# Two sparse-graph layers on one core: the first 28 neighbour gathers taken from the input itself and normalised in their ring, the sorting words made inside the step loop, the zero fill of the sums in pieces, 14 steps gathered by SyncE

## The chip, the cores and the metric

One core of a Trainium2 chip runs the whole kernel. The metric is the device time of that core in microseconds; lower is better. Each number below is of one execution or the median of several; a difference under about 0.2% (4.6 us) can't be told from none for this kernel.

## The reference, cut to what matters

```python
h = x_hat @ H                    # x_hat = layernorm(x), 6250 x 256; H is 256 x 256, made of gnn_weight
out = segment_sum(edge_weight[:, None] * h[src], dst)     # 100000 edges, sorted by dst
x = x + tanh(batchnorm(out))
y = layernorm(x)                 # then an attention layer over 131072 other edges, unsorted (edge_index),
x = x + moe(y)                   # whose softmax scores pick 2 of 4 experts for each node
```

The first layer sums weighted rows of the normalised x over sorted edges; the product with H comes after the sum. The second layer needs its edges sorted by destination (the kernel does that itself), a gather of one node row per edge, a running softmax over each node's edges, and dense experts over all nodes.

## The kernel before

**Start.** SyncE loads the edge lists and the 6250 rows of x in 7 chunks (L553). VectorE takes the moments of each chunk (L1093, L1096), ScalarE normalises it in place (L811), and SyncE stores it to the scratch tensor x1_d (L558, shown as x_d in the profile). PE transposes the edge lists so that each column holds the 128 sources of one step (L1645), and VectorE copies them to step_src (L1114).

**The step loop.** The 100000 edges are 782 steps of 128 edges. A step needs 128 rows of x1_d in SBUF; PE multiplies them with a weighted one-hot matrix (4 matmul records a step, L1770) and VectorE adds the product to the accumulator (L1311) and builds a later one-hot (L1161). The rows come in two ways. 771 steps are gathered by GpSimd (POOL in the profile), one indirect DMA each (L751), into a ring of 32 slots; before a group of 8 it waits until the slots are free. The 11 steps of the list BY_SP (96, 160, ... 736) are gathered by SyncE (SP), row by row: 8 loads of 16 indices (L593) and 128 DMAs of 1 KB (L596) into one buffer called spare. SyncE may begin the rows of a step only when PE is done with the SyncE step before, since there is one spare (the wait of L591, which the profile books at L593). SyncE's queue is in program order: chunk stores, parameters, zero fill of adst_d (L576), a second load of x for the residual (L583, L584), then these rows.

**Woven into the loop.** The other layer's edges are sorted by VectorE, one piece after each step from step S0 = 2 on (L1209), with the partition crossings through PE and ScalarE; a histogram by ScalarE (L828, L829) and PE (L1675), one batch each 11 steps; blocks of the product with H by PE (L1707). The sort ends with the piece after step 725. Its words are made before the loop on VectorE (L1169 to L1179).

**After the loop.** SyncE, once its last row is issued, fills sums_d with 12 MB of zeros (L598), stores the sorted words (L602), and reads them back shifted, in 128 DMAs (L607). VectorE meanwhile has the batchnorm, the residual and the second layernorm of 49 tiles (L1382, L1387), and among those takes the words at L1334. POOL scatters one value per node (L762, 49 times, as the table groups are ready), gathers one row (L767), and then starts 784 gathers for the second layer (L777), about 1.25 us apart, which the rest of the kernel waits for.

Of the kernel before, what the change touches and what calls it, by code (L numbers as in the profile page):

```python
# [22 lines left out]
P = 128  # L23
# [41 lines left out]
def gnn_moe(nc, x, src, dst, edge_weight, gnn_w, gnn_gamma, gnn_beta, w_gat, att_src, att_dst, b_gat,  # L65
# [16 lines left out]
    RG, RS, OS = 8, 32, 14  # L82
    RB = RS // RG
    assert REST > 0 and GS + HS <= ROWB * P
# [15 lines left out]
    BY_SP = [k for k in range(P // 2, GS) if k % (P // 2) == P // 4]  # L100
# [16 lines left out]
    GR = 8  # L117
    HT = 16
# [34 lines left out]
    PAUSE, S0 = 8, 2  # L153
# [30 lines left out]
    HSTEP = 11  # L184

    def step_hist(h):

        return HSTEP * (h + 1) + 4

    COUNTED = step_hist(HB - 1) + 8  # L190
    assert COUNTED + 8 < GS and step_up(PB) < GS

    ctx = ExitStack()
    with ctx:
# [20 lines left out]
        winf = regC[0:1, 3 * D:3 * D + ROWB * P]  # L215
        uabs = regC[:, 8 * D:8 * D + ROWB * P]
        uew = regC[:, 12 * D:12 * D + ROWB * P]
        at = RS * D + OS * WN + NT * 6
        xt = regC[:, at:at + 2 * KD * P].rearrange("p (a k n) -> p a k n", a=2, k=KD)
        assert at + 2 * KD * P <= RC  # L220
        w1s = regC[:, 0:NE * KD * FF].rearrange("p (e k f) -> p e k f", e=NE, k=KD)
# [45 lines left out]
        assert D + 2 * ROWB * P <= HT * P  # L267
        hh = olf[:, 0:MF * TB].rearrange("p (m t) -> p m t", m=MF)
# [29 lines left out]
        mv1 = sb("mv1", [P, NT, 2])  # L298
        sd1 = sb("sd1", [P, NT])
        rs1 = sb("rs1", [P, NT])  # L300
        nb1 = sb("nb1", [P, NT])
# [87 lines left out]
        def grown(h):  # L389

            r = h % GR
            before = max(0, min(2, GP - GL * RG - 2 * r))
            return s_grow[r], (h // GR + 1) * (16 * HT) + 16 * before

# [56 lines left out]

        def slot(s):

            return bank[s % SB][:, 0:KD * WN]
# [36 lines left out]
        s_row = [sem(f"s_row{g}") for g in range(RB)]  # L491
# [36 lines left out]
        def every(ap, n):  # L528

            return ap.unsqueeze(1).to_broadcast([ap.shape[0], n, ap.shape[1]])  # L530

# [4 lines left out]
        def _(sp):  # L536
# [51 lines left out]
            for j, k in enumerate(BY_SP):  # L588
# [68 lines left out]
            sp.wait_ge(s_adz, 16 * 3)  # L657
# [59 lines left out]
        def _(pool):  # L717
# [14 lines left out]

            pool.wait_ge(s_uns, 1)
            uns = pool.value_load(unsorted[0:1, 0:1], min_val=0, max_val=1)
            with pool.If(uns > 0):
                pool.wait_ge(s_x1d, 16 * LOADS)
                pool.wait_ge(s_idx, 1)
                with pool.Fori(0, GS) as k:
                    pool.wait_ge(s_uidx, k + 1)
                    pool.sem_inc(s_begun, 1)  # L740
                    pool.indirect_dma_start(rows[:, 0, :], None, x1_d,
                                            bass.IndirectOffsetOnAxis(ap=idxr[:, 0, 0:1], axis=0)).then_inc(s_urow, 16)
                pool.wait_ge(s_uprod, 1 + GS * CB)
# [3 lines left out]
            for i, k in enumerate(BY_POOL):  # L747
                g = i // RG
                if i % RG == 0 and g >= RB:
                    pool.wait_ge(s_step, BY_POOL[i - RS + RG - 1] + 1)  # L750
                pool.indirect_dma_start(rows[:, i % RS, :], None, x1_d,  # L751
                                        bass.IndirectOffsetOnAxis(ap=step_src[:, k:k + 1], axis=0)
                                        ).then_inc(landing(i)[0], 16)
# [3 lines left out]
            pool.wait_ge(s_adz, 16 * 3)  # L757
# [41 lines left out]
        def _(act):  # L799
# [3 lines left out]
            for c in range(LOADS + 1):  # L803
                if c < LOADS:
                    part = slice(c * LN, (c + 1) * LN)
                    act.wait_ge(s_mv1, c + 1)
                    act.activation(sd1[:, part], mv1[:, part, 1], ACT.Sqrt, bias=eps[:, :], scale=1.0).then_inc(s_sd1, 1)
                if c:
                    act.wait_ge(s_rs1, c)
                    for n in range((c - 1) * LN, c * LN):  # L810
                        ins = act.activation(xa[:, n, :], xa[:, n, :], ACT.Identity, bias=nb1[:, n:n + 1], scale=rs1[:, n:n + 1])  # L811
                    ins.then_inc(s_x1, 1)
# [59 lines left out]

            blocks = {ready(b) + ACT_BLOCK: b for b in woven}
            for k in range(GS):
                if k in blocks:
# [7 lines left out]
                if k % HSTEP == 0 and k // HSTEP < HB:  # L883
                    histogram(k // HSTEP)
# [162 lines left out]
        def _(dve):  # L1047
# [30 lines left out]
            for p in sorted({k % P for k in BY_SP}):  # L1078
                v.mark(dve.tensor_copy(row_indices(p), esf[p:p + 1, :, :].rearrange("p c e -> p (c e)")))
# [5 lines left out]
            dve.sem_inc(s_dl, 1)  # L1085
            v(dve.tensor_scalar(etmp, edf, 0.0, float(WN - 1), ALU.max, ALU.min))
# [12 lines left out]
            def norms(c):  # L1099
                part = slice(c * LN, (c + 1) * LN)  # L1100
# [10 lines left out]
            for b in range(2):  # L1111
                dve.wait_ge(s_tr, 1)
                w = min(4 * P, ROWB * P - b * 4 * P)
                ins = dve.tensor_copy(step_src[:, b * 4 * P:b * 4 * P + w], bank[1 + b][:, 0:w])  # L1114
            ins.then_inc(s_idx, 1)
# [9 lines left out]
            dve.tensor_copy(unsorted[:, :], disorder[:, :]).then_inc(s_uns, 1)  # L1125

# [37 lines left out]
            for k in range(OS):  # L1164
                weighted(k)

            dve.wait_ge(s_gat, 32)
            s0, s1 = srt[0][:, :].bitcast(i32), srt[1][:, :].bitcast(i32)
            v.mark(dve.tensor_scalar(sint[:, :], sint[:, :], float(N - 1), 0.0, ALU.min, ALU.max))  # L1169
            v(dve.tensor_scalar(srt[0][:, :], kint[:, :], 0.0, 2.0**33, ALU.is_lt, ALU.mult))  # L1170
            v(dve.tensor_tensor(srt[0][:, :], srt[0][:, :], kint[:, :], ALU.add))
            v(dve.tensor_scalar(kint[:, :], srt[0][:, :], float(N), 2.0**17, ALU.min, ALU.add))
            v.mark(dve.tensor_single_scalar(s1, kint[:, :], P - 1, ALU.bitwise_and))
            v(dve.tensor_single_scalar(s0, kint[:, :], 13, ALU.logical_shift_left))
            v(dve.tensor_tensor(s0, s0, sint[:, :], ALU.bitwise_or))
            v.mark(dve.tensor_scalar(lof, s1, -1.0, 0.5, ALU.mult, ALU.add))
            v(dve.tensor_scalar(srt[0][:, :], srt[0][:, :], sgf[:, 0:1], None, ALU.mult))
            v(dve.tensor_single_scalar(s1, kint[:, :], 7, ALU.arith_shift_right))
            v(dve.tensor_scalar(hif, s1, -1.0, 2.0**10 + 0.5, ALU.mult, ALU.add))  # L1179
            dve.sem_inc(s_lof, 1)  # L1180
            dve.wait_ge(s_par, 16 * 16)

            for k in range(KD):
                for q in range(2):
                    v(dve.tensor_tensor(wt[:, :], wg[:, k, 0:HE], attb[:, q, :], ALU.mult))
                    v(dve.tensor_reduce(wg[:, k, HE + q * H:HE + (q + 1) * H], wt[:, :].rearrange("p (h e) -> p h e", h=H),
                                        AX.X, ALU.add))
            dve.sem_inc(s_wg, 1)
# [114 lines left out]
            sorter = sorting()  # L1303
            blocks = {ready(b) + DVE_BLOCK: b for b in woven}
            for k in range(GS):
# [7 lines left out]
                if k + OS < GS:  # L1313
                    weighted(k + OS)
                if k >= S0:
# [323 lines left out]
        def _(pe):  # L1639

            pe.wait_ge(s_dl, 1)
            pe.wait_ge(s_cst, 2)
            for q, of in enumerate((esf, edf, eww)):
                for c in range(ROWB):
# [10 lines left out]
            with pe.If(uns > 0):  # L1655
# [3 lines left out]
                with pe.Fori(0, GS) as k:  # L1659
                    pe.wait_ge(s_urow, (k + 1) * 16)  # L1660
                    for g in range(CB):
                        t = min(WW, NT - g * WW)
                        pe.wait_ge(s_usel, k * CB + (g + 2))
                        for m in range(KD):
                            ins = pe.matmul(bank[m][:, 0:t * P], rows[:, 0, m * P:(m + 1) * P],
# [72 lines left out]
            for k in range(GS):  # L1738
# [12 lines left out]
                if (k - 4) % HSTEP == 0 and 0 < (k - 4) // HSTEP <= HB:  # L1751
                    histogram((k - 4) // HSTEP - 1)
# [8 lines left out]
                else:  # L1761
# [3 lines left out]
                    if first:  # L1765
# [126 lines left out]
```

## Time and profile before

| what | us |
|---|---|
| median of 3 runs | 2296.04 (2293.29 to 2296.51) |
| the profiled execution, its own time | 2291.44 |
| its span | 2289.6 |
| POOL busy, of the span | 1611.2 (70%) |
| PE busy, of the span | 1850.5 (81%) |
| VectorE / ScalarE busy | 1030.8 / 1049.2 |
| granted TensorE clock, mean | 0.738 |

Read it by stages. Until about 53 us there is the normalisation; from there to about 1054 us the step loop; to 1156 us the node stage; to 2146 us the second gather beside the experts; then the end. POOL is the engine that has no pause in the two long stages. SP and SPq stand for SyncE, whose DMA issues are not counted as busy.

### The profile page before, as it was taken

Reading aid. Unit: us, or ns where it says so; the run is one execution under the profiler, and the core shown is the slowest. Engines: PE = TensorE matmul, PEld = TensorE weight load, DVE = VectorE, ACT = ScalarE, POOL = GpSimd, SP = SyncE. Lnnn points to the kernel's source line nnn. Section 1 sums busy time; section 2 is a strip of 40 time slices with the busy share of each in tenths; the row PEclk is TensorE's granted clock in tenths of the full one; section 3 lists DMA queues with packets and bytes.
Section 4 is the critical chain, followed back from the end, with each engine's and each line's share of the span. In section 5 each row is a group of like instructions: output and inputs, shape, how many; then the busy total and the mean of one; then the engine's idle time right before and its main releaser. Section 6 shows DMA issues by size and latency. Waiting matters only on the chain.

```text
span 2289.6 us, 37208 instructions
## 1 busy us (share of the span) xinstructions
PE 1850.5 (81%) x8979; PEld 1549.7 (68%) x8979; DVE 1030.8 (45%) x3863; ACT 1049.2 (46%) x3308; POOL 1611.2 (70%) x1672
## 2 busy tenths in 40 slices
PE   1588888887888778777899999999998999981048
PEld 0578878777887777766757777777776666761037
DVE  7667665566565665664800223222313122131347
ACT  6765666767667666304162333333333223320036
POOL 1777777777777777773577777777777777777470
PEclk7555555655656555555579999999999998996569
DMA  8933333333333333391612122122122212124486
GB/s 271 253 106 104 105 105 107 104 105 104 104 104 106 103 105 105 107 313 60 199 45 47 35 60 60 35 60 60 35 60 48 48 35 60 35 61 137 170 260 211
DMA packets 171835, 242.40 MB, mean 106 GB/s; under 512 B 43562, under 2 KB 128697, under 8 KB 171524
## 3 DMA queue, kind: packets, MB, share of 16 engines
q0 software_dynamic: 65328, 111.54, 20.7%
q1 hardware_dynamic: 106324, 128.96, 16.8%
q14 instruction: 134, 1.10, 0.2%
q8 instruction: 49, 0.80, 0.1%
HBM read 166.83 MB, written 73.54 MB: 105 GB/s over the span
## 4 chain that ended last, share of the span: by engine, by line
POOL 59%; issue 20%; PE 9%; DMA 4%; DVE 3%; ACT 3%; SPq 2%; POOLq 0%; DVEq 0%; ACTq 0%
POOL grow L777 33%; POOL regC L751 24%; PE bank L1770 4%; PE bank L1865 2%; POOL adst_d L762 2%; DMA srt_d<-srt 2%; SPq L607 2%; DMA regC<-x_d,regE 1%; ACT regA L811 1%; PE bank L1707 1%; ACT ol L828 1%; PE bank L1681 1%; PE bank L1863 1%; ACT ohf L829 0%; POOL grow L794 0%
## 5 line engine op out<-in xcount | busy, mean ns | idle before, releaser
L751 POOL DMA_INDIRECT regC<-x_d,regE x771 | 757.8, 983 | 284.3 <-issue 229.8
L777 POOL DMA_INDIRECT grow<-node_d,srt x784 | 751.2, 958 | 238.9 <-issue 238.6
L1770 PE MATMUL bank<-regC 128*128 128x64 f32 x3084 | 652.1, 392 | 168.8 <-DMA regC<-x_d,regE 146.3
L1770 PEld LDWEIGHTS bank<-regC 128*128 128x128 f32 x3084 | 621.8, 303 | 191.9 <-DMA regC<-x_d,regE 163.2
L828 ACT ACTIVATE ol<-iof,sint 128x128 bf16<-128x128 f32 x1024 | 400.2, 391 | 50.1 <-PE bank L1675 43.2
L1817 PE MATMUL bank<-regB,regC 128*128 (+2 forms) x1600 | 385.1, 393 | 34.2 <-ACT ol L942 33.7
L1311 DVE TENSOR_TENSOR regB<-regB,bank 128x128 f32 x782 | 224.7, 287 | 373.6 <-PE bank L1770 351.9
L942 ACT ACTIVATE ol<-bank,b1s 128x256 f32<-128x256 f32 (+1 forms) x400 | 176.5, 475 | 469.8 <-PE bank L1828 461.7
L1827 PE MATMUL bank<-regC,ol 128*128 128x256 f32 x1568 | 386.1, 390 | 0.5 <-ACT ol L942 0.5
L1817 PEld LDWEIGHTS bank<-regB,regC 128*128 128x128 f32 x1600 | 298.5, 195 | 113.0 <-ACT ol L942 42.7
L1827 PEld LDWEIGHTS bank<-regC,ol 128*128 128x128 f32 x1568 | 293.4, 193 | 71.2 <-issue 31.9
L829 ACT ACTIVATE ohf<-iohi,kint 128x50 bf16<-128x50 f32 x1024 | 333.6, 326 | 0.0
L1209 DVE TENSOR_TENSOR srt<-srt 128x256 f32<-128x256 f32 x612 | 257.2, 420 | 0.0
L1161 DVE TENSOR_SCALAR regC<-iof,regE 128x64 f32<-128x64 f32 x782 | 253.1, 325 | 4.6 <-issue 4.2
L1455 DVE COPY regA<-grow 128x384 f32<-128x384 f32 x50 | 32.0, 640 | 405.8 <-DMA grow<-node_d,srt 402.5
L1469 DVE TENSOR_TENSOR ohf<-regA,ol 128x512 f32<-128x512 f32 x25 | 17.4, 696 | 316.4 <-ACT ol L971 316.4
L1828 PE MATMUL bank<-regC,ones 1*128 1x256 f32 x392 | 136.0, 426 | 0.0
L1828 PEld LDWEIGHTS bank<-regC,ones 1*128 1x128 f32 x392 | 57.3, 182 | 65.1 <-issue 65.1
L848 ACT ACTIVATE regB<-bank 128x512 f32<-128x512 f32 (+2 forms) x26 | 13.5, 570 | 163.3 <-PE bank L1707 163.3
L762 POOL DMA_INDIRECT adst_d<-tab,sidx x49 | 48.4, 988 | 51.6 <-DVE tab L1401 37.2
L1852 PE MATMUL bank<-ident,cin 128*20 128x128 f32 x4 | 1.0, 412 | 93.1 <-DVEq L1505 93.1
L970 ACT ACTIVATE ol<-ol 128x128 f32<-128x128 f32 x32 | 9.9, 309 | 142.0 <-DVEq L1466 130.7
(343 smaller groups left out, 1606.5 us busy)
## 6 DMA issues: line engine op xcount, KB each, us to landing
y_d<-regA SPq DMA_DIRECT2D x49, 512.0 KB, 3.4
grow<-x_d SPq DMA_DIRECT2D x1408, 1.0 KB
x_d<-regA SPq DMA_DIRECT2D x14, 896.0 KB, 4.1
grow<-node_d,srt POOLq DMA_INDIRECT x784, 2.4
regC<-x_d,regE POOLq DMA_INDIRECT x771, 3.6
sums_d<-zero SPq DMA_DIRECT2D x1, 12288.0 KB
sums_d<-regA SPq DMA_DIRECT2D x32, 384.0 KB, 3.5
regB<-y_d SPq DMA_DIRECT2D x24, 512.0 KB, 4.1
```

The lines of the kernel that those rows point to most:

```text
L751: pool.indirect_dma_start(rows[:, i % RS, :], None, x1_d, bass.IndirectOffsetOnAxis(ap=step_src[:, k:k + 1], axis=0)).then_inc(landing(i)[ ...
L777: pool.indirect_dma_start(gslot(h)[:, t, :], None, node_d, bass.IndirectOffsetOnAxis(ap=srcu[:, h * HT + t:h * HT + t + 1], axis=0)).then_ ...
L828: act.activation(ol[:, h % 2, t, :], iof[:, :], ACT.Sign, bias=lof[:, c:c + 1], scale=1.0)
L829: ins = act.activation(oh[:, h % 2, t, :], iohi[:, :], ACT.Sign, bias=hif[:, c:c + 1], scale=1.0)
L942: act.activation(hh[:, m, 0:T], bank[m][:, 0:T], ACT.Gelu, bias=b1s[:, e, m:m + 1], scale=1.0).then_inc(s_hh, 1)
L1161: return dve.tensor_scalar(onehot[:, k % OS, :], iof[:, 0:WN], stcol[:, 1, k:k + 1], stcol[:, 2, k:k + 1], ALU.is_equal, ALU.mult).then_in ...
L1209: dve.tensor_tensor(out[at], x[at], y[at], op).then_inc(s_so, 1)
L1311: dve.tensor_tensor(acc[:, :, bass.ds(w, WN)], acc[:, :, bass.ds(w, WN)], slot(k).rearrange("p (k n) -> p k n", k=KD), ALU.add).then_inc(s ...
L1770: ins = pe.matmul(slot(k)[:, m * WN:(m + 1) * WN], given[:, m * P:(m + 1) * P], onehot[:, k % OS, :], start=True, stop=True)
L1817: ins = pe.matmul(bank[m][:, 0:T], w1s[:, e, k, m * P:(m + 1) * P], x3T[:, k, bass.ds(i * TB, T)], start=k == 0, stop=k == KD - 1)
L1827: pe.matmul(bank[4 + a][:, 0:D], hh[:, k, a * P:(a + 1) * P], w2s[:, e, k, :], start=k == 0, stop=False)
L1828: ins = pe.matmul(bank[4 + a][:, 0:D], ones[0:1, 0:P], b2s[0:1, e, :], start=False, stop=True)
```

## The change

- EARLY = 28: the gathers of steps 0 to 27 read x, not x1_d, as soon as the indices are there; VectorE takes the moments of the rows in the ring (row_stats) and ScalarE normalises them there, four steps at a time. PE waits for that instead of the landing. The other POOL gathers read x1_d as before, after all its chunks are stored.
- Groups of the ring are 4 slots, not 8 (RG).
- BY_SP is every 52nd step from 60 to 736: 14 steps, 128 rows each. POOL has 768: 28 early and 740 others.
- The 12 MB of zeros leave SyncE's queue; ScalarE issues them as 8 DMAs at steps 100, 170, ... 590.
- The sorting words are made by VectorE in the loop, one operation a step from step 4; the sort starts at step 18 (ends after step 741); the histogram starts at step 22 with a batch each 10 steps.
- The transposed sources are copied to step_src before the moments of x.

```diff
-    RG, RS, OS = 8, 32, 14
+    RG, RS, OS = 4, 32, 14
+    EARLY = 28
-    BY_SP = [k for k in range(P // 2, GS) if k % (P // 2) == P // 4]
+    BY_SP = list(range(60, 740, 52))
-    PAUSE, S0 = 8, 2
+    PAUSE, P0, S0 = 8, 4, 18
-    HSTEP = 11
+    HSTEP, H0 = 10, 22
+        PIECES = 8
+        zero_steps = {100 + 70 * i: i for i in range(PIECES)}
@@ SyncE
-            sp.dma_start(sums_d[0:E2, :].rearrange("(p t) w -> p (t w)", p=P).rearrange("p (q z) -> p q z", z=P),
-                         every(zero[:, 0:P], RUN * W // P)).then_inc(s_adz, 16)
@@ GpSimd
+            def row_gather(i, table):
+                k = BY_POOL[i]
+                pool.indirect_dma_start(rows[:, i % RS, :], None, table,
+                                        bass.IndirectOffsetOnAxis(ap=step_src[:, k:k + 1], axis=0)
+                                        ).then_inc(landing(i)[0], 16)
+            pool.wait_ge(s_idx, 1)
+            for i in range(EARLY):
+                row_gather(i, x)
...
-            for i, k in enumerate(BY_POOL):
+            for i in range(EARLY, GP):
                 g = i // RG
                 if i % RG == 0 and g >= RB:
                     pool.wait_ge(s_step, BY_POOL[i - RS + RG - 1] + 1)
+                row_gather(i, x1_d)
@@ ScalarE
+                    for n in range(part.start, part.stop):
+                        row = xa[:, n, :] if n < NT else rows[:, n - NT, :]
+                        ins = act.activation(row, row, ACT.Identity, bias=nb1[:, n:n + 1], scale=rs1[:, n:n + 1])
...
+            def zero_sums(i):
+                q = RUN * W // P // PIECES
+                act.dma_start(sums_d[0:E2, :].rearrange("(p t) w -> p (t w)", p=P).rearrange("p (q z) -> p q z", z=P)[:, i * q:(i + 1) * q, :],
+                              every(zero[:, 0:P], q)).then_inc(s_adz, 16)
@@ VectorE
+            def row_stats(g):
+                rows_in, landed, first = landing(g * RG)
+                dve.wait_ge(rows_in, landed)
+                for i in range(g * RG, (g + 1) * RG):
+                    ins = dve.bn_stats(st1[:, i, :], rows[:, i, :])
+                v(ins)
+                for i in range(g * RG, (g + 1) * RG):
+                    ins = dve.bn_aggr(mv1[:, NT + i, :], st1[:, i, :])
+                ins.then_inc(s_mv1, 1)
...
+                if k % RG == 0 and k // RG + 3 < EG:
+                    row_stats(k // RG + 3)
+                if k % RG == 0 and k // RG + 2 < EG:
+                    norms(LOADS + k // RG + 2)
+                if k >= P0:
+                    next(edge_words, None)
@@ TensorE
-                    if first:
+                    if i < EARLY:
+                        pe.wait_ge(s_x1, LOADS + i // RG + 1)
+                    elif first:
                         pe.wait_ge(rows_in, landed)
```

Where the first SyncE step stands on PE: before, behind 96 steps (the rows ahead of the one with grow, two instructions a step).

```order
L1770 MATMUL bank<-regC 128x64 x30
L1675 MATMUL bank<-ohf,ol 128x50 x16
L1770 MATMUL bank<-regC 128x64 x22
...
L1727 MATMUL bank<-ident,regA 128x128 x2
L1770 MATMUL bank<-regC 128x64 x2
L1770 MATMUL bank<-regC,grow 128x64 x2
L1770 MATMUL bank<-regC 128x64 x4
```

And in the changed kernel, where grow in the row's inputs is again the spare of SyncE:

```order
L1840 MATMUL bank<-regC 128x64 x72
L1743 MATMUL bank<-ohf,ol 128x50 x16
L1840 MATMUL bank<-regC 128x64 x8
L1783 MATMUL bank<-wg,ones 128x24 x2
L1840 MATMUL bank<-regC 128x64 x12
L1743 MATMUL bank<-ohf,ol 128x50 x16
L1840 MATMUL bank<-regC 128x64 x20
L1743 MATMUL bank<-ohf,ol 128x50 x16
L1840 MATMUL bank<-regC 128x64 x8
L1840 MATMUL bank<-regC,grow 128x64 x2
```

The first step that needs SyncE's rows has moved from behind 96 steps to behind 60 (120 instructions), and the histogram's first batch behind 36.

SyncE's queue in the changed kernel, from the zero fill of adst_d to its first rows (L598 and L599 are the second load of x, L608 the first 16 indices, L611 a row):

```order
L591 DMA adst_d<-zero 3712x1x148
L592 DMA sums_d<-sinkrow 1x24
L598 DMA regA<-in_x_dram 128x7x256 x6
L598 DMA regA<-in_x_dram 128x6x256
L599 DMA regA<-in_x_dram 106x256
L608 TENSOR_LOAD grow
L610 ISA
L611 DMA grow<-x_d 1x256
```

Nothing has moved here: the rows of SyncE stand behind the second load of x, as they did.

## Rows read from the trace of the kernel before

**Rows 1.** The page, costliest groups: line, engine, count, busy us, mean ns, idle before.

```profile
L751 POOL DMA_INDIRECT regC<-x_d,regE x771 | 757.8, 983 | 284.3 <-issue 229.8
L777 POOL DMA_INDIRECT grow<-node_d,srt x784 | 751.2, 958 | 238.9 <-issue 238.6
```

**Rows 2.** Timeline, POOL, both ends of its gathers in the loop: start, length.

```profile
52.77 1.11 POOL L751 DMA_INDIRECT regC<-x_d,regE  x1 [49.68 <-DMA x_d<-regA]
...
1044.32 0.95 POOL L751 DMA_INDIRECT regC<-x_d,regE  x1 [0.31 <-issue]
```

**Rows 3.** Timeline, VectorE, three accumulations near the loop's end.

```profile
1047.71 0.29 DVE L1311 TENSOR_TENSOR regB<-regB,bank 128x128 f32 x1 [0.20 <-DVE regB L1311]
...
1052.62 0.29 DVE L1311 TENSOR_TENSOR regB<-regB,bank 128x128 f32 x1 [0.57 <-PE bank L1770]
1053.47 0.29 DVE L1311 TENSOR_TENSOR regB<-regB,bank 128x128 f32 x1 [0.56 <-PE bank L1770]
```

**Rows 4.** Timeline, SyncE's queue, the second load of x.

```profile
65.90 26.55 SPq L583 DMA_DIRECT2D regA<-in_x_dram  x7
92.49 1.71 SPq L584 DMA_DIRECT2D regA<-in_x_dram  x1
```

**Rows 5.** L593 and L596 in windows of SyncE's 1st, 2nd and last step: first and last start.

```profile
L596 SPq DMA_DIRECT2D grow<-x_d x128: 224/225/2156, 95.8 to 160.8; - x128
...
L593 SPq TENSOR_LOAD <-grow x8: 1133/1230/1284, 189.1 to 245.6; - x8
L596 SPq DMA_DIRECT2D grow<-x_d x128: 224/225/260, 190.4 to 253.6; - x128
...
L593 SPq TENSOR_LOAD <-grow x8: 1130/1232/1399, 918.1 to 974.8; - x8
L596 SPq DMA_DIRECT2D grow<-x_d x131: 224/225/260, 900.1 to 982.5; - x131
```

**Rows 6.** Waits of SyncE's queue between 90 and 990 us.

```profile
SPq L593 <- PE bank L1770: 181.2, 10, 28.0
```

**Rows 7.** Timeline, PE, the matmuls of SyncE's first step.

```profile
187.97 1.06 PE L1770 MATMUL bank<-regC,grow 128*128 128x64 f32 x4
```

**Rows 8.** Chain of waits: three landings, of a chunk store, a word row, a scattered row.

```profile
47.57 4.92 DMA x_d<-regA
...
1089.23 1.34 DMA srt<-srt_d
...
2172.05 2.15 DMA sums_d<-arow,fidx
```

**Rows 9.** Timeline, SyncE's queue: store of the words, first of the 128 reads.

```profile
996.89 32.86 SPq L602 DMA_DIRECT2D srt_d<-srt  x1
...
1036.38 0.74 SPq L607 DMA_DIRECT2D srt<-srt_d  x2
```

**Rows 10.** Timeline, VectorE's wait for the words, then POOL's first gather of the second layer.

```profile
1090.60 0.69 DVE L1334 TENSOR_SCALAR kint<-srt 128x1024 int32<-128x1024 int32 x1 [12.22 <-DMA srt<-srt_d]
...
1156.45 0.96 POOL L777 DMA_INDIRECT grow<-node_d,srt  x1 [0.30 <-issue]
```

**Rows 11.** Windows: length, busy PE, PEld, DVE, ACT, POOL, granted clock, DMA share, GB/s.

```profile
80.00:85.00 5.00, 5.00 (x25) 5.00 (x25) 4.96 (x19) 5.00 (x21) 3.78 (x5) 0.50 1.08 348
200.00:400.00 200.00, 175.93 (x1005) 166.11 (x1005) 128.46 (x462) 126.56 (x472) 152.45 (x157) 0.55 0.37 105
```

**Rows 12.** Timeline: edge offsets, moments and scaling of a chunk, step sources, a block.

```profile
12.19 1.09 DVE L1084 TENSOR_TENSOR ol<-ol,wv 128x896 f32<-128x896 f32 x1
...
22.29 2.38 DVE L1093 BATCH_NORM_STATS2 regC<-regA 128x6 f32<-128x256 f32 x7
22.41 3.55 ACT L811 ACTIVATE regA<-regA,nb,rs 128x256 f32<-128x256 f32 x7
...
41.02 1.15 DVE L1114 CAST regE<-bank 128x512 uint32<-128x512 f32 x2
...
1038.33 3.83 PE L1707 MATMUL bank<-regB,grow 128*128 128x384 f32 x8
```

More of the change, by code:

```diff
@@ L104, in gnn_moe @@
     GL = GP // RG - 1
-    assert GP - GL * RG <= 2 * 8
+    PAIRS = 4
+    assert GP - GL * RG <= 2 * PAIRS and BY_POOL[0:EARLY] == list(range(EARLY))
     def landing(i):
@@ L110, in landing @@
             g = i // RG
-            return s_row[g % RB], 16 * (RG * (g // RB) + RG), i % RG == 0
+            return s_grow[g % RB], 16 * (RG * (g // RB) + RG), i % RG == 0
         pair = (i - GL * RG) // 2
-        return s_grow[pair], 16 * min(2, GP - GL * RG - 2 * pair), (i - GL * RG) % 2 == 0
+        return s_row[pair], 16 * min(2, GP - GL * RG - 2 * pair), (i - GL * RG) % 2 == 0
     E2 = edge_index.shape[1]
@@ L117, in gnn_moe @@
     GR = 8
+    assert RB == GR
     HT = 16
@@ L183, in gnn_moe @@
     PE_UP, PE_DOWN = 4, 3
-    HSTEP = 11
+    HSTEP, H0 = 10, 22
     def step_hist(h):
-        return HSTEP * (h + 1) + 4
+        return H0 + HSTEP * (h + 1) + 4
     COUNTED = step_hist(HB - 1) + 8
+    assert all(k % P for k in BY_SP)
     assert COUNTED + 8 < GS and step_up(PB) < GS
@@ L267, in gnn_moe @@
         assert D + 2 * ROWB * P <= HT * P
+        winf = olf[0:1, D:D + ROWB * P]
+        uabs, uew = [srt[i][:, 0:ROWB * P] for i in range(2)]
         hh = olf[:, 0:MF * TB].rearrange("p (m t) -> p m t", m=MF)
@@ L296, in gnn_moe @@
         sinkrow = sb("sinkrow", [1, W])
[L298 to L301, printed above, removed]
+        mv1 = sb("mv1", [P, NT + EARLY, 2])
+        sd1 = sb("sd1", [P, NT + EARLY])
+        rs1 = sb("rs1", [P, NT + EARLY])
+        nb1 = sb("nb1", [P, NT + EARLY])
         gam = sb("gam", [P, KD])
@@ L391, in grown @@
             r = h % GR
-            before = max(0, min(2, GP - GL * RG - 2 * r))
+            before = RG * len(range(r, GL, RB))
             return s_grow[r], (h // GR + 1) * (16 * HT) + 16 * before
@@ L490, in gnn_moe @@
         s_idx, s_oh, s_hist, s_sel, s_step, s_acc = [sem(n) for n in ("s_idx", "s_oh", "s_hist", "s_sel", "s_step", "s_acc")]
-        s_row = [sem(f"s_row{g}") for g in range(RB)]
+        s_row = [sem(f"s_row{g}") for g in range(PAIRS)]
         s_sprow = sem("s_sprow")
@@ L530, in every, with normed @@
             return ap.unsqueeze(1).to_broadcast([ap.shape[0], n, ap.shape[1]])
+        def normed(c):
+            if c < LOADS:
+                return slice(c * LN, (c + 1) * LN)
+            return slice(NT + (c - LOADS) * RG, NT + (c - LOADS + 1) * RG)
         block = ctx.enter_context(nc.Block())
@@ L740, in _ @@
                     pool.sem_inc(s_begun, 1)
-                    pool.indirect_dma_start(rows[:, 0, :], None, x1_d,
+                    pool.indirect_dma_start(urow, None, x1_d,
                                             bass.IndirectOffsetOnAxis(ap=idxr[:, 0, 0:1], axis=0)).then_inc(s_urow, 16)
@@ L750, in _ @@
                     pool.wait_ge(s_step, BY_POOL[i - RS + RG - 1] + 1)
-                pool.indirect_dma_start(rows[:, i % RS, :], None, x1_d,
-                                        bass.IndirectOffsetOnAxis(ap=step_src[:, k:k + 1], axis=0)
-                                        ).then_inc(landing(i)[0], 16)
+                row_gather(i, x1_d)
             pool.wait_ge(s_gnn, 1)
             pool.iota(icol, pattern=[[1, RUN]], base=0, channel_multiplier=0).then_inc(s_icol, 1)
-            pool.wait_ge(s_adz, 16 * 3)
+            pool.wait_ge(s_adz, 16 * (2 + PIECES))
             pool.wait_ge(s_seidx, 1)
@@ L802, in _ @@
             act.activation(regB[:, :].rearrange("p (q z) -> p q z", z=P), every(zero[:, 0:P], NT * D // P), ACT.Copy).then_inc(s_zacc, 1)
-            for c in range(LOADS + 1):
-                if c < LOADS:
-                    part = slice(c * LN, (c + 1) * LN)
+            for c in range(LOADS + EG + 1):
+                if c < LOADS + EG:
                     act.wait_ge(s_mv1, c + 1)
-                    act.activation(sd1[:, part], mv1[:, part, 1], ACT.Sqrt, bias=eps[:, :], scale=1.0).then_inc(s_sd1, 1)
+                    act.activation(sd1[:, normed(c)], mv1[:, normed(c), 1], ACT.Sqrt, bias=eps[:, :], scale=1.0).then_inc(s_sd1, 1)
                 if c:
                     act.wait_ge(s_rs1, c)
-                    for n in range((c - 1) * LN, c * LN):
-                        ins = act.activation(xa[:, n, :], xa[:, n, :], ACT.Identity, bias=nb1[:, n:n + 1], scale=rs1[:, n:n + 1])
+                    part = normed(c - 1)
+                    for n in range(part.start, part.stop):
+                        row = xa[:, n, :] if n < NT else rows[:, n - NT, :]
+                        ins = act.activation(row, row, ACT.Identity, bias=nb1[:, n:n + 1], scale=rs1[:, n:n + 1])
                     ins.then_inc(s_x1, 1)
@@ L882, in _ @@
                     products_copy(tiles[k - XP - 2] // LN)
-                if k % HSTEP == 0 and k // HSTEP < HB:
-                    histogram(k // HSTEP)
+                if (k - H0) % HSTEP == 0 and 0 <= (k - H0) // HSTEP < HB:
+                    histogram((k - H0) // HSTEP)
                 if k in up:
@@ L1077, in _ @@
             v(dve.tensor_copy(edf, edi))
-            for p in sorted({k % P for k in BY_SP}):
-                v.mark(dve.tensor_copy(row_indices(p), esf[p:p + 1, :, :].rearrange("p c e -> p (c e)")))
+            dve.sem_inc(s_dl, 1)
+            v.mark(dve.tensor_copy(growf[:, FREE:FREE + ROWB * P].bitcast(u32), esf.rearrange("p c e -> p (c e)")))
             v.wait()
@@ L1085, in _ @@
             dve.sem_inc(s_dl, 1)
+            for b in range(2):
+                dve.wait_ge(s_tr, 1)
+                w = min(4 * P, ROWB * P - b * 4 * P)
+                ins = dve.tensor_copy(step_src[:, b * 4 * P:b * 4 * P + w], bank[1 + b][:, 0:w])
+            ins.then_inc(s_idx, 1)
             v(dve.tensor_scalar(etmp, edf, 0.0, float(WN - 1), ALU.max, ALU.min))
@@ L1108, in _ @@
                     norms(c - 1)
-            norms(LOADS - 1)
[L1111 to L1115, printed above, removed]
+            def row_stats(g):
+                rows_in, landed, first = landing(g * RG)
+                dve.wait_ge(rows_in, landed)
+                if g == 0:
+                    dve.wait_ge(s_mv1, LOADS)
+                for i in range(g * RG, (g + 1) * RG):
[4 more added lines that the diff above has]
+                ins.then_inc(s_mv1, 1)
+            row_stats(0)
+            row_stats(1)
+            norms(LOADS - 1)
             for q in range(1, 3):
@@ L1125, in _ @@
             dve.tensor_copy(unsorted[:, :], disorder[:, :]).then_inc(s_uns, 1)
+            norms(LOADS)
             dve.wait_ge(s_uns, 1)
@@ L1180, in _ @@
[L1180 to L1188, printed above, removed]
+            row_stats(2)
+            norms(LOADS + 1)
@@ new lines, in edges @@
+            def edges():
+                dve.wait_ge(s_gat, 32)
+                s0, s1 = srt[0][:, :].bitcast(i32), srt[1][:, :].bitcast(i32)
+                v.mark(dve.tensor_scalar(sint[:, :], sint[:, :], float(N - 1), 0.0, ALU.min, ALU.max))
+                yield
+                v(dve.tensor_scalar(srt[0][:, :], kint[:, :], 0.0, 2.0**33, ALU.is_lt, ALU.mult))
+                yield
+                v(dve.tensor_tensor(srt[0][:, :], srt[0][:, :], kint[:, :], ALU.add))
+                yield
+                v(dve.tensor_scalar(kint[:, :], srt[0][:, :], float(N), 2.0**17, ALU.min, ALU.add))
+                yield
+                v.mark(dve.tensor_single_scalar(s1, kint[:, :], P - 1, ALU.bitwise_and))
+                yield
+                v(dve.tensor_single_scalar(s0, kint[:, :], 13, ALU.logical_shift_left))
+                yield
+                v(dve.tensor_tensor(s0, s0, sint[:, :], ALU.bitwise_or))
+                yield
+                v.mark(dve.tensor_scalar(lof, s1, -1.0, 0.5, ALU.mult, ALU.add))
+                yield
+                v(dve.tensor_scalar(srt[0][:, :], srt[0][:, :], sgf[:, 0:1], None, ALU.mult))
+                yield
+                v(dve.tensor_single_scalar(s1, kint[:, :], 7, ALU.arith_shift_right))
+                yield
+                v(dve.tensor_scalar(hif, s1, -1.0, 2.0**10 + 0.5, ALU.mult, ALU.add))
+                dve.sem_inc(s_lof, 1)
+                yield
+                dve.wait_ge(s_par, 16 * 16)
+                for k in range(KD):
+                    for q in range(2):
+                        v(dve.tensor_tensor(wt[:, :], wg[:, k, 0:HE], attb[:, q, :], ALU.mult))
+                        v(dve.tensor_reduce(wg[:, k, HE + q * H:HE + (q + 1) * H], wt[:, :].rearrange("p (h e) -> p h e", h=H),
+                                            AX.X, ALU.add))
+                dve.sem_inc(s_wg, 1)
@@ L1301, in gnn_stats @@
                 ins.then_inc(s_bn, 1)
-            sorter = sorting()
+            edge_words, sorter = edges(), sorting()
             blocks = {ready(b) + DVE_BLOCK: b for b in woven}
@@ L1664, in _ @@
                         for m in range(KD):
-                            ins = pe.matmul(bank[m][:, 0:t * P], rows[:, 0, m * P:(m + 1) * P],
+                            ins = pe.matmul(bank[m][:, 0:t * P], urow[:, m * P:(m + 1) * P],
                                             wide[:, 0:t, :].rearrange("p a b -> p (a b)"), start=True, stop=True)
@@ L1750, in _ @@
                     turned(buf_down(down[k]))
-                if (k - 4) % HSTEP == 0 and 0 < (k - 4) // HSTEP <= HB:
-                    histogram((k - 4) // HSTEP - 1)
+                if (k - H0 - 4) % HSTEP == 0 and 0 < (k - H0 - 4) // HSTEP <= HB:
+                    histogram((k - H0 - 4) // HSTEP - 1)
                 if k == COUNTED + 3:
```

27 lines of the change are left out of this document (8 added, 19 removed).

## The prediction

> **What bounds the kernel now.** I read the costliest groups first. POOL issues 771 gathers in the step loop and 784 in the second layer, and its idle time in both is nearly all "issue", its own pace [rows 1]. Then the timeline of POOL: the first gather starts at 52.77, when the last chunk of x1_d has landed, and the last ends at 1044.32 + 0.95 = 1045.3 [rows 2]. That is 992.5 us for 771, 1.287 each, with no pause: POOL's count sets the loop, which ends 8.5 us later at 1053.8 [rows 3].
>
> Then the queue that runs beside it. SyncE gathers 11 steps. One costs it 64.7 us: its first load of indices starts at 189.1, its last DMA at 253.6 and takes 0.2; the last step of all has 918.1 to 982.7, 64.6 [rows 5]. It may start only when PE has finished the SyncE step before: PE is done with step 96 at 187.97 + 1.06 = 189.03, and the load starts at 189.1 [rows 5, 7]. Steps 64 apart last 63 x 1.287 = 81.1 us, so SyncE waits 181.2 us in 10 waits [rows 6] and binds nobody. Its first step starts at 94.3, 1.4 us of index load ahead of the first DMA at 95.8 [rows 5], since the second load of x holds the queue to 94.2 [rows 4].
>
> After the loop, VectorE waits 12.2 us for the sorted words, and POOL starts the 784 gathers at 1156.45 [rows 10]. Without that wait it would be 1156.45 - 12.2 - 1053.8 = **90.5 us after the loop's end**; and it is 1156.45 - 1090.6 = **65.9 us after the words**. From there on the change touches nothing on the path (POOL's pace again [rows 1]), so the start of these gathers carries straight to the end.
>
> **The change on POOL alone.** The indices are ready at about 14.4 instead of 42.2: VectorE has the offsets at 13.3, and two copies of 1.15 us together follow [rows 12]. 28 gathers of 1.29 us then end near 50.5, inside the time in which POOL stood still. They bring 28 x 128 KB = 3.7 MB, at the loop's 105 GB/s, beside the stores of the chunks, 0.9 MB for each 3.6 us of ScalarE [rows 12], 250 GB/s; together that is slightly over the 348 of a saturated stretch [rows 11], so I let the last chunk store land 2 us later than its 4.92 us [rows 8], at 54.8 (bounds 0 and 5 us). From 54.8, 740 gathers x 1.287 = 952 end at 1007, and the loop at 1015.6: **38 us less**. The zeros leave SyncE's queue, where they stood ahead of the store of the words, which took 32.9 us to issue [rows 9], so the words would be in time, and the start of the 784 gathers would come to 1015.6 + 90.5 = 1106, 50 us earlier. That needs SyncE to keep up.
>
> **SyncE does not.** Its first step is now 60, not 96. PE would reach it at about 54.8 + 32 x 1.287 = 96. SyncE starts it at 94.3 as before plus 1 us for what is ahead of it (bounds 0 and 3): the second load of x is still in front. Issue 66.7 us (94.3 to 161.0, the first step of before [rows 5]), landing of the last row 1.3 (a 4 KB row of words took 1.34 [rows 8]; bounds 1.0 and the 2.15 of a scattered row), the step on PE 1.1 [rows 7]: done at **164.4**. The ring lets POOL run 28 to 31 steps past it, to about 136, and there it stands for some 30 us; the head start is gone. PE, VectorE and the sort stand too, for nearly 70 us.
>
> Each of the 13 others needs 64.6 + 1.3 + 1.1 = **67.0 us** from step to step. POOL needs 51 x 1.287 = 65.6 for the same stretch and PE, busy 175.93 us in 155 steps (200 us over 1.287), 1.13 x 52 = 59 [rows 11]. So the SyncE chain is the slowest of the three throughout: step 736 is done at 164.4 + 13 x 67.0 = 1035.4.
>
> The zero fill is now 8 DMAs of 1.5 MB from ScalarE. No row shows two such queues. Below: nothing. Above: SyncE's first step, issued into the backlog of the second load of x, took 66.7 against 64.6, 2.1 us more [rows 5], for some 10 us of backlog; eight times that is 17. A piece is 1.5 MB at about 243 GB/s (348 less the gathers' 105), 6 us. I take half a microsecond each, **4 us**, since the backlog of before stood in SyncE's own queue and this one does not: step 736 at 1039.4.
>
> The tail: 45 more steps. POOL's last 16 gathers (21 us) are shorter than PE's 45 x 0.85 us [rows 3] = 38.3, and a block of the product with H adds 3.8 [rows 12]: the loop ends at **1081.5**, 27.7 us later than before. Gathers of the second layer: 1081.5 + 90.5 = **1172.0**. The words: the sort now ends with step 741, 5 x 0.85 + 0.3 later, 1044.0; the store lands in 4 (between a word row's 1.34 and a chunk store's 4.92 [rows 8]), 0.9 to the first read by my estimate, 1036.38 to 1090.6 = 54.2 for the reads [rows 9, 10]: 1103.1, + 65.9 = 1169.0. The two paths nearly tie; the later counts, and VectorE's 12.2 us of waiting are paid back in it.
>
> Costs put at nothing: the moments and scales of 28 rows (VectorE 2.38 / 7 = 0.34 us a row for the first pass, ScalarE 3.55 / 7 = 0.5 [rows 12]: some 10 and 14 us for 28 rows) and the sorting words in the loop lie in the nearly 70 us in which both wait for step 60; without that cover they would be paid in full ahead of the first steps. POOL's wait for a group of 4 instead of 8 is never last.
>
> **Sum.** 1172.0 - 1156.45 = **+15.6** on the profiled execution's 2291.4, that is 2307; the median stands 4.6 above that execution, so **2311**.
>
> A page against the trace: the landing term goes by 1.34 us, a row that this trace has. The Trainium skill ("DMA: Bandwidth & Descriptors", section "Anatomy of one DMA") puts a fixed cost of about 2.0 us on a DMA, most of it the receipt of the last write. By that the estimate would be 14 x 0.7 = 9 us more, 2320.
>
> **Rivals.**
> 1. *SyncE's queue comes out of the second load of x early enough.* Hardware queues had to share with gathers in 53 to 100 us, and 28 of those have already been made. The load holds SyncE 28.3 us [rows 4]. The sign turns if step 60 is ready 15.6 us earlier; if the hold vanished it would be 28 us, 2283. Against: POOL issues at the same pace there, and 348 GB/s is the limit [rows 11]. 0.08.
> 2. *POOL stays the bound,* because SyncE's steps go faster than in any row: 2296 - 50 = 2246. It would take a step of under 60 us and an early start. Against: the two late steps shown differ by 0.1 us. 0.05.
> 3. *The landing costs 2.15 us* [rows 8], not 1.3: 14 x 0.85 = 12 more, 2323. For it: SyncE's rows land beside POOL's and the zeros. 0.1. This is the case that the page's rule above speaks for.
> 4. *PE or ScalarE can't do the 51 steps between two SyncE steps in 67 us,* or the zero pieces hold SyncE at their upper bound: 1.5 us a step pair, or 13 more on the zeros, 2325 to 2345. PE has 8 us in hand [rows 11]. 0.07.
> 5. *The change does not do what it says* for the early rows (PE waits for the normalised rows beyond step 28): nothing follows, since everything waits for step 60 anyway. Part of the forecast.
>
> **How the numbers follow.** Forecast 0.7: its own range is from 2297 (no delay of the start, landing 1.0, zeros free: -9; tail at 0.29 + 0.20 = 0.49 us a step, as at 1047.7 [rows 3], so that the words path ends it: -5) to 2330 (+2, +12, and 5 of the 13). A measurement tells 0.2%, 4.6 us, from no change. Of the forecast's 0.7, 0.06 lies under 2300.6. Rival 1's 0.08 is 0.05 faster and 0.03 same. Slower: 0.64 + 0.1 + 0.07 = 0.81, less 0.05 for causes I have not named, which I give to the other two: 0.76. Faster: 0.05 + 0.05 + 0.02 = 0.12. Same: 0.06 + 0.03 + 0.03 = 0.12. The range 2295 to 2335 leaves out rivals 1 and 2 and the end of 4.
>
> **What would show it.** A PE wait of 60 us or more before step 60, ended by SyncE's rows; POOL idle near 136 to 167 us; SyncE hardly waiting for PE (under 5 us in all, 181 before); 67 us from one SyncE step to the next; loop end near 1081; VectorE's wait for the words under 3 us; the 784 gathers starting near 1172. It is wrong if POOL's gathers run through to 1007, or if SyncE's rows start well before 94.

## The result and the profile after

The changed kernel takes 2308.5 us (median of 4 runs, 2305.23 to 2310.49) against 2296.28 for the kernel before (median of 4); the ratio is 1.0053, 95% interval 1.0036 to 1.0071. It is slower by 12.2 us; 2311 was forecast. Its profiled execution took 2309.06 us, span 2307.0, which is 17.6 us above the profiled execution before (15.6 forecast).

The page's groups show as much idle time before POOL's gathers of x1_d as before, 283.9 us, but less of it is its own pace: 206.1, against 229.8 [rows 1].

```profile
L748 POOL DMA_INDIRECT regC<-x_d,regE x740 | 731.3, 988 | 283.9 <-issue 206.1
L798 POOL DMA_INDIRECT grow<-node_d,srt x784 | 755.2, 963 | 238.9 <-issue 238.9
L1840 PE MATMUL bank<-regC,grow 128*128 128x64 f32 x56 | 15.2, 424 | 157.8 <-DMA grow<-x_d 157.8
```

The third line is new in kind. The matmuls of the 14 SyncE steps were preceded by 157.8 us of PE waiting for SyncE's rows; before, no SyncE step had a wait of PE in front of it. The waits over the whole span (total, times, longest):

```profile
PE bank L1840 <- DMA grow<-x_d: 157.8, 14, 27.9
POOL regC L748 <- PE bank L1840: 71.8, 63, 18.3
```

And SyncE's own, in a window of 60 to 1060 us, to be read against the 181.2 us of [rows 6]:

```profile
SPq L608 <- PE bank L1840: 43.2, 13, 6.9
```

43.2 us in 13 waits is 3.3 us each: hardly more than the landing of the last row and the step on PE, 1.1. SyncE never waits for PE to arrive. It is the bound.

Where the chain begins, SyncE's queue (timeline; compare [rows 4]):

```profile
67.09 24.08 SPq L598 DMA_DIRECT2D regA<-in_x_dram  x7
91.22 2.20 SPq L599 DMA_DIRECT2D regA<-in_x_dram  x1
95.02 105.36 SPq L611 DMA_DIRECT2D grow<-x_d  x204
```

The second load of x holds it to 93.4, as it did to 94.2. The first row goes at 95.0. PE (timeline):

```profile
129.60 2.77 PE L1840 MATMUL bank<-regC 128*128 128x64 f32 x12
160.26 1.12 PE L1840 MATMUL bank<-regC,grow 128*128 128x64 f32 x4 [27.89 <-DMA grow<-x_d]
161.17 3.19 PE L1840 MATMUL bank<-regC 128*128 128x64 f32 x14
...
1039.85 1.11 PE L1840 MATMUL bank<-regC,grow 128*128 128x64 f32 x4 [19.52 <-DMA grow<-x_d]
```

PE is done with step 60 at 161.4 and with step 736 at 1041.0: 879.6 us for 13 periods, 67.7 each. What one period is made of, from SyncE's loads (L608) and rows (L611) in windows of its first, second and third step; the columns are durations min/median/max in ns, then first and last start, as in [rows 5]:

```profile
L608 SPq TENSOR_LOAD <-grow x8: 1278/1297/1442, 93.5 to 151.4; - x8
L611 SPq DMA_DIRECT2D grow<-x_d x128: 217/218/1527, 95.0 to 159.0; - x128
...
L608 SPq TENSOR_LOAD <-grow x8: 1158/1258/1302, 161.4 to 219.9; - x8
L611 SPq DMA_DIRECT2D grow<-x_d x128: 217/218/1272, 162.8 to 227.9; - x128
...
L608 SPq TENSOR_LOAD <-grow x8: 1132/1230/1287, 230.4 to 285.8; - x8
L611 SPq DMA_DIRECT2D grow<-x_d x128: 217/218/253, 231.7 to 293.8; - x128
```

The third step takes 230.4 to 294.0, 63.6 us; the second 161.4 to 228.1, 66.7. The maximum of a DMA's issue is 253 ns in the one and 1272 in the other: ScalarE issued a zero piece at 197.7 (first and last start of the 8 pieces):

```profile
L898 ACTq DMA_DIRECT2D sums_d<-zero x8: 378/378/444, 197.7 to 848.8; - x8
```

POOL (timeline), its head start, its stop behind step 60, and its last gather of the loop:

```profile
14.35 1.22 POOL L748 DMA_INDIRECT regC<-in_x_dram,regE  x1 [11.26 <-DVE regE L1119]
...
48.38 0.94 POOL L748 DMA_INDIRECT regC<-in_x_dram,regE  x1 [0.30 <-issue]
55.37 0.94 POOL L748 DMA_INDIRECT regC<-x_d,regE  x1 [6.05 <-DMA x_d<-regA]
...
145.79 0.94 POOL L748 DMA_INDIRECT regC<-x_d,regE  x1 [0.30 <-issue]
165.06 0.94 POOL L748 DMA_INDIRECT regC<-x_d,regE  x1 [18.33 <-PE bank L1840]
...
1063.57 0.95 POOL L748 DMA_INDIRECT regC<-x_d,regE  x1 [0.31 <-issue]
```

The 28 early gathers lie between 14.4 and 49.3, where POOL stood still before. Its last gather of the loop is nevertheless 19 us later than in [rows 2]. The end of the loop on VectorE, SyncE's 128 reads of the words (L619), the words taken by VectorE (no wait in front: L1402), and the first gather of the second layer:

```profile
1080.43 0.29 DVE L1373 TENSOR_TENSOR regB<-regB,bank 128x128 f32 x1 [0.57 <-PE bank L1840]
...
1050.27 53.12 SPq L619 DMA_DIRECT2D srt<-srt_d  x128
...
1105.25 0.80 DVE L1402 TENSOR_SCALAR kint<-srt 128x1024 int32<-128x1024 int32 x1
...
1171.19 0.97 POOL L798 DMA_INDIRECT grow<-node_d,srt  x1 [0.30 <-issue]
```

Loop end 1080.7 against 1053.8, +26.9; VectorE's 12.2 us of waiting are gone; the gathers start at 1171.2 against 1156.45, +14.7. From there to the end it is 1135.8 us against 1133.2, which the change was not to touch; over the kernels below this part is 1134.3 to 1140.8, and why it differs was not looked into.

### The profile page after: what moved, and what is told of

Its sections match the earlier page's. It is cut to its first block, busy times and chain, and to the rows that moved or that the text cites. A ratio compares the mean times of both kernels' runs of the same rounds, so it can differ in the third digit from the quotient of the medians.

```text
span 2307.0 us, 38494 instructions
## 1 busy us (share of the span) xinstructions
PE 1853.3 (80%) x8979; PEld 1558.8 (68%) x8979; DVE 1037.0 (45%) x3932; ACT 1063.7 (46%) x3343; POOL 1616.4 (70%) x1669
## 4 chain that ended last, share of the span: by engine, by line
POOL 35%; SPq 31%; issue 22%; PE 6%; DVE 2%; ACT 2%; DMA 2%; POOLq 0%; DVEq 0%; ACTq 0%
POOL grow L798 33%; SPq L611 20%; SPq L608 6%; SPq L610 3%; PE bank L1840 2%; POOL adst_d L783 2%; PE bank L1935 2%; ACT regA L833 1%; DMA grow<-x_d 1%; SPq L598 1%; PE bank L1933 1%; POOL grow L815 0%; PE bank L1775 0%; PE bank L1871 0%; SPq L592 0%
## 5 line engine op out<-in xcount | busy, mean ns | idle before, releaser
L748 POOL DMA_INDIRECT regC<-x_d,regE x740 | 731.3, 988 | 283.9 <-issue 206.1
L1840 PE MATMUL bank<-regC 128*128 128x64 f32 x3072 | 645.1, 394 | 31.3 <-DVE regB L1373 23.5
L1840 PE MATMUL bank<-regC,grow 128*128 128x64 f32 x56 | 15.2, 424 | 157.8 <-DMA grow<-x_d 157.8
L1840 PEld LDWEIGHTS bank<-regC,grow 128*128 128x128 f32 x56 | 12.6, 313 | 160.5 <-DMA grow<-x_d 160.5
```

The source lines that it names most:

```text
L748: pool.indirect_dma_start(rows[:, i % RS, :], None, table, bass.IndirectOffsetOnAxis(ap=step_src[:, k:k + 1], axis=0)).then_inc(landing(i) ...
L1840: ins = pe.matmul(slot(k)[:, m * WN:(m + 1) * WN], given[:, m * P:(m + 1) * P], onehot[:, k % OS, :], start=True, stop=True)
```

## The experiments

The theory (A): the chain of SyncE steps sets the loop, because it starts late, behind the second load of x, and then takes 67.7 us a step; the head start is spent waiting for step 60. Rivals: (B) the work of the early part (moments and scaling in the ring, words in the loop) costs what is lost; (C) the zero pieces do. "Ratio" is against the kernel before, with its 95% interval.

**e1, the SyncE steps of before.**

```diff
-    BY_SP = list(range(60, 740, 52))
+    BY_SP = list(range(96, 740, 64))
```

> The changed kernel with the 11 SyncE steps of before (96, 160, ... 736). Theory A (the chain of SyncE steps sets the loop, because it starts behind the second load of x at step 60 and then has a step each 67.7 us): 63 gathers between two SyncE steps are 81 us, so SyncE waits again and POOL is the bound. POOL's first x1 gather at 55.4, about 7 us of early waits, 743 x 1.287: last gather near 1019, loop end near 1027, second layer's gathers start near 1118, time about 2255. Rival B (the in-ring normalisation and the words in the loop cost what is lost): these are all still in, so about 2300 or more. Rival C (the zero pieces cost it): 2300 or more as well.

2254.2 us (ratio 0.9815, 0.980 to 0.983). Everything else of the change is in, and it now gains 42 us on the kernel before. The timeline of POOL has no stop after 90 us, and:

```profile
1018.10 0.95 POOL L748 DMA_INDIRECT regC<-x_d,regE  x1 [0.30 <-issue]
...
1114.04 0.96 POOL L798 DMA_INDIRECT grow<-node_d,srt  x1 [0.30 <-issue]
```

SyncE's waits (60 to 1060 us) are back:

```profile
SPq L608 <- PE bank L1840: 148.0, 10, 18.6
```

The list of SyncE steps alone costs 54 us. B falls as the cause, and so does C taken by itself: the zero pieces are all here and cost nothing while SyncE has time to spare, as its 148 us of waiting show. What they cost beside the dense list is the matter of e3.

**e2, only step 60 taken back.**

```diff
-    BY_SP = list(range(60, 740, 52))
+    BY_SP = list(range(112, 740, 52))
```

> The changed kernel with SyncE steps 112, 164, ... 736: the spacing of 52 is kept, only step 60 goes back to POOL. Theory A: SyncE's first rows are ready at 161 as now, and PE reaches step 112 only at about 170, so PE waits little for them; then 12 periods of 67.7 us put step 736 at about 987, inside the ring's reserve of 28 gathers (36 us). Loop end near 1029, start of the second layer's gathers near 1120, about 2257. If instead the period of 67.7 against POOL's 65.6 is what costs (and not the start), most of the loss would stay: 2295 or more.

2267.2 us (0.9873, 0.9859 to 0.9887), 10 above the expectation. So 41 of the 54 us hang on the first step of the list. The rest hangs on the period: I had PE at step 112 at about 170, when POOL has its gather; PE started its matmuls at 188.6, so the chain of 12 x 67.7 us began there and ended at 1002.2, and the loop at 1041.8 (e1: 1023.6). The share of the period is 13 us, which I had put near zero.

**e3, the zero pieces by SyncE after its last row.**

```diff
-                if k in zero_steps:
-                    zero_sums(zero_steps[k])
...
+            q = RUN * W // P // PIECES
+            for i in range(PIECES):
+                sp.dma_start(sums_d[0:E2, :].rearrange("(p t) w -> p (t w)", p=P).rearrange("p (q z) -> p q z", z=P)[:, i * q:(i + 1) * q, :],
+                             every(zero[:, 0:P], q)).then_inc(s_adz, 16)
             sp.wait_ge(s_so, SORTED)
```

> The changed kernel with its 8 zero pieces issued by SyncE after its last row, as the one zero fill was before. Theory A: SyncE steps with a piece in them (issue 66.3 instead of 63.7 us in the trace of the change) lose 2.3 us each, so step 736 comes 16 to 18 us earlier, near 1024, loop end near 1064; but the store of the words stands behind the zeros again (53 us from the zero fill's issue to its landing in the kernel before), the words are taken near 1131, and the second layer's gathers start near 1197: about 2334. Rival C (the pieces are what made the change slower): 2296 or less.

2326.5 us (1.0131, 1.0117 to 1.0146). The 13 periods of SyncE are now 65.8 to 66.5 us, where the changed kernel's are 65.9 to 69.9; step 736 is done at 1019.2 instead of 1041.0, the loop at 1065.5. Then the words wait, as expected (timeline of SyncE, and VectorE's wait):

```profile
1017.09 38.85 SPq L615 DMA_DIRECT2D sums_d<-zero  x8
1055.98 4.68 SPq L619 DMA_DIRECT2D srt_d<-srt  x1
```

```profile
DVE kint L1405 <- DMA srt<-srt_d: 30.1, 1, 30.1
```

So the pieces cost the SyncE chain 20 us (859.7 against 879.6 from step 60 to 736), and still earn their place: 18 us net here, since the words are not held behind 39 us of zeros. Of the 54 us that the dense list loses to e1, up to 20 are thus the pieces acting through its chain, more than the 12 us by which the change is slower. No run has the dense list with pieces that cost nothing and the words in time.

**e4, SyncE's step made shorter.**

```diff
-                for e0 in range(0, P, HS):
+                for e0 in range(0, P - 2 * HS, HS):
...
-                    pe.wait_ge(s_sprow, 16 * P * (BY_SP.index(k) + 1))
+                    pe.wait_ge(s_sprow, 16 * (P - 2 * HS) * (BY_SP.index(k) + 1))
```

> The changed kernel with 96 of the 128 rows gathered in each SyncE step (the other 32 rows of spare keep what was there, so the sums of these 14 steps are incomplete). Theory A: 16 us less for each SyncE step: step 60 ready near 145, 51.7 us a step, under POOL's 65.6, so POOL is the bound: loop end near 1023, second layer's gathers start near 1114, about 2251. Rivals B and C: nothing of theirs is touched, so within 5 us of 2308.

2252.7 us (0.981, 0.9796 to 0.9824). Nothing was altered but the length of SyncE's work (32 of 128 rows are left out in 14 steps, so the sums are incomplete), in the place where the theory has the bound, and 56 us go. Step 60 starts on PE at 143.4 (160.3), the loop ends at 1025.1.

**e5, 13 steps that SyncE could just keep.**

```diff
-    BY_SP = list(range(60, 740, 52))
+    BY_SP = list(range(84, 740, 54))
```

> The changed kernel with 13 SyncE steps, 84, 138, ... 732: first step where PE arrives as the rows do (T(84) about 161), and 53 gathers (68.2 us) between two against SyncE's 67.7 us. Theory A: POOL is just the bound, two gathers fewer than in the kernel with 96, 160, ...: loop end near 1021, about 2252 (2254 measured there).

2256.6 us (0.9818, 0.9804 to 0.9832): no better than e1 with 11 steps. SyncE's periods were 66.3 to 69.2, 67.9 us on average, and its waits 38.3 us in 12, so it has nothing to spare; PE still waited 94.7 us for it in all. POOL has no stop over 1 us after 91.0, and its last gather ends at 1020.9 (e1: 1019.0): the two run level. Two gathers fewer for POOL (2.6 us) don't show.

**e6, e1 without the early gathers.** The rows of steps 0 to 27 come from x1_d with the others.

```diff
-    EARLY = 28
+    EARLY = 0
-    BY_SP = list(range(60, 740, 52))
+    BY_SP = list(range(96, 740, 64))
-            row_stats(0)
-            row_stats(1)
-            norms(LOADS)
-            row_stats(2)
-            norms(LOADS + 1)
```

> The changed kernel without the early gathers and the in-ring normalisation (EARLY = 0, all 28 steps gathered from x1 with the others) and with the 11 SyncE steps of before; zeros in pieces, words in the loop. POOL is the bound: first gather at 52.8, 771 x 1.287, last near 1045, loop end near 1054 as before; VectorE does not wait for the words any more, so the second layer's gathers start near 1144: about 2284. Against 2254 with the early gathers: these are worth 30 us, the zeros out of SyncE's queue 12.

2283.7 us (0.9937, 0.9923 to 0.9951). What is left of the change, above all zeros in pieces and words in the loop, is worth 12 to 14 us, about the wait that [rows 10] show; the early gathers 29.5 us more (2254.2; 28 by the two ratios).

**e7, the changed kernel without the early gathers.** The edit of e6 without the line of BY_SP.

> The changed kernel with EARLY = 0, its 14 SyncE steps kept. Theory A: POOL reaches the ring's limit behind step 60 only near 171, SyncE's rows for 60 are there at 161 as now, and the chain of 67.7 us a step ends at the same 1041: the time stays within 4 us of 2308, that is, the head start of 28 gathers is worth nothing beside this list of SyncE steps. Rival B (the early part costs or gains by itself): 2338 if the head start is worth what its 28 gathers are, or 2290 if the in-ring work costs.

2314.3 us (1.0069, 1.0053 to 1.0084), 5.8 above the change's median and 2 us outside what I allowed; the kernel before was itself 1.8 higher beside these runs, and the two ratios' intervals overlap. Its loop ends at 1083.2 (1080.7), after the same chain: PE starts step 60 at 161.1 and step 736 at 1042.8. What is worth 29.5 us beside 11 SyncE steps is worth 2.5 us of the loop, 6 of the medians and 4 by the ratios, beside these 14.

**e8, the second load of x out of SyncE's queue.**

```diff
@@ SyncE: the 8 DMAs of the second load removed
@@ ScalarE
+            xr_steps = (18, 24, 34, 44, 54, 64, 70, 76)
+            def load_again(c):
+                if c == 0:
+                    act.wait_ge(s_x1d, 16 * LOADS)
+                if c == LOADS:
+                    act.dma_start(xa[0:LAST, NT - 1, :], x[(NT - 1) * P:N, :]).then_inc(s_xr, 16)
+                else:
+                    n0, n1 = c * LN, min((c + 1) * LN, NT - 1)
+                    act.dma_start(xa[:, n0:n1, :], x[n0 * P:n1 * P, :].rearrange("(n p) d -> p n d", p=P)).then_inc(s_xr, 16)
...
+                if k in xr_steps:
+                    load_again(xr_steps.index(k))
```

> The changed kernel with its 14 SyncE steps, the second load of x taken out of SyncE's queue and issued in 8 pieces by ScalarE at steps 18 to 76. Theory A: SyncE's first row starts near 67 instead of 93.5; the 8 pieces cost it some 2.3 us each as the zero pieces do, partly within the first step; step 60 ready near 138, 22 us earlier, and all 13 that follow with it: loop end near 1058, about 2286. If the start behind the second load is not what counts: within 5 us of 2308.

2286.1 us (0.995, 0.9936 to 0.9964). SyncE's first row goes at 68.6 (timeline):

```profile
60.46 5.86 SPq L592 DMA_DIRECT2D sums_d<-sinkrow  x1
68.63 31.07 SPq L607 DMA_DIRECT2D grow<-x_d  x64
```

PE starts step 60 at 136.1 instead of 160.3, the loop ends at 1057.5 instead of 1080.7: 24 us at the start of the chain are 23 at its end and 22 in the time.

## Why the prediction was right, point by point

- **SyncE's first step behind the second load of x.** Right. Start 95.3 forecast, 93.5 measured; step 60 done at 164.4 forecast, 161.4 measured. e8 shows that this start carries to the end.
- **The period.** 67.0 and 4 us of zeros in all were forecast, 67.3 a step with both; measured 67.7. Two terms in it were mis-sized and nearly cancel, which is luck. *The issue of 128 rows* was set at 64.6 and is 63.6 where no piece disturbs it: the median DMA takes 218 ns here and 225 in [rows 5], 0.9 us in 128, or 13 over 13 periods. *The zero pieces* were set at 4 us; they cost 20 (e3). Seven of SyncE's steps took 65.5 to 66.7 us instead of 63.6; the eighth piece came at 563.7 as a step's last rows were under way, and PE started 4.9 us after SyncE's last issue instead of about 1.3. The step that failed is my choice of half a microsecond each "since the backlog of before stood in SyncE's own queue and this one does not". It gave 4 us where the runs show 20. The upper bound, 2.1 each from SyncE's first step in [rows 5], 17 in all, was still 3 short: ScalarE's pieces held SyncE's issue no less than its own backlog did.
- **The landing.** 1.3 us forecast, 1.0 to 1.6 measured in 13 of 14 steps. The fixed cost of about 2.0 us (the Trainium skill, "DMA: Bandwidth & Descriptors", "Anatomy of one DMA") is given there for DMAs that GpSimd issues, and the prediction left that out. It is not what these rows show: they are SyncE's, 1 KB each into SBUF. Rival 3 falls with it. The same page's section "Issuing engines are not separate DMA queues" says that DMAs started by different engines run on the same 16 DMA engines and interleave. The runs agree as far as they go: ScalarE's 8 pieces cost SyncE's chain 20 us. That is the rule I should have weighed the zero pieces by.
- **The tail.** 42.1 us from step 736 to the loop's end forecast, 39.7 measured. Start of the second layer's gathers 1172.0 against 1171.2: the end of step 60 and the tail came 3.0 and 2.4 us below the forecast, the 13 periods 4.6 above. The words were forecast at 1103.1; their last read is issued at 1103.4 and lands 1.1 us later, 0.7 us before VectorE takes them. The two paths did nearly tie, and the loop's came last.
- **What I said would be seen.** PE was to wait 60 us or more before step 60; it waited 27.9. The mechanism is there but PE came at 132, not at 96. The 96 took POOL's pace for the last 32 steps and nothing for the 28 before them, and left out two things. With POOL's rows in hand the early steps went at up to 2.5 us each (step 12 was accumulated at 79.0, step 16 at 89.0), as VectorE works through the sorting words there, one operation of 0.7 to 1.2 us behind a step; in e7, where no early row is normalised, these four steps still take 7.9 us. The moments and scales come on top: ScalarE scales a group of four (L833) each 4 to 8 us and waits for VectorE's moments between them (timeline):

```profile
73.45 0.30 ACT L827 ACTIVATE sd<-mv,eps 128x4 f32<-128x4 f32 x1 [5.41 <-DVE mv L1155]
73.72 2.08 ACT L833 ACTIVATE regC<-regC,nb,rs 128x256 f32<-128x256 f32 x4
80.97 0.30 ACT L827 ACTIVATE sd<-mv,eps 128x4 f32<-128x4 f32 x1 [5.18 <-DVE mv L1155]
```

  And from step 17 at 89.1 on, PE took 43 steps in 43.3 us, 1.0 each, with one wait of 4.7: its own work of 0.85 to 1.13 us a step had no place in the 96 for the first 28. So POOL, too, stopped three times on the way, 8.5 us in all, and reached the ring's end at 146.7, not 136; its stop was 18.3 us, not 30. None of it counts in this kernel, since step 60 is later than all of it, but the early stops do in e1. SyncE was to wait under 5 us for PE in all; it waited 43.2, since the landing and the step on PE, 2.4 us a period in the forecast's own sum, are such a wait.
- **Rivals.** 1 (SyncE's queue free earlier) did not happen in the change, but e8 made it happen and its price was right: 1 us a microsecond. 2 is the kernel e1 or e4: 2246 forecast for POOL as the bound, 2254 and 2253 measured; POOL's 8.5 us of early stops, which I had not counted, are about the difference. 4: PE and ScalarE kept the 51 steps within the period, but its other half did happen: the zero pieces held SyncE beyond their upper bound. It does not show in the time because the shorter issue, the start and the tail were over-estimated by about as much.

## What to carry to other kernels

A helper engine that shares the work has its own chain: when it can start and how long one piece takes. Before giving it more, write that chain down beside the main one. Here the steps stood 19% closer together and began 36 steps earlier, while the helper's queue was blocked until 93 us: 54 us lost, up to 20 of them through the zero pieces, to save three gathers of 1.29 us, and a head start of 28 gathers was hidden with them. If a change with a good part measures as slightly slower, look for the new wait before discarding it: the same change with the old list (e1) is 42 us faster than the kernel before.

## What the runs showed of the hardware

- A 1.5 MB DMA issued by ScalarE lengthens SyncE's issue of its own small DMAs: behind seven of the 8 pieces one to four of them took 0.5 to 1.3 us instead of 0.22, and at one of these a load of 16 indices took 3.0 instead of 1.26. It is 20 us in 8 pieces (e3), though the queues are different ones (q1 and q10 on the page). Without the pieces no row in the loop after SyncE's first took over 0.26 us to issue (e3).
- 12 MB of zeros took SyncE 38.9 us to issue in 8 DMAs (e3), and the 0.5 MB store behind them 4.7 us; as one DMA of 12 MB the issue took 0.58 us and the store behind it 32.9 [rows 9]. From the first issue to the end of the store's it is 43.6 us in the one and 47.0 in the other: nearly the same time, shown at another instruction.
